# Routing of a fused transformer block: rows of three of four batches normalised inside the last attention round

## The edit

- Rows of batches 0, 1 and 2 are squared on ACT in the last round, at steps 2, 6 and 14 (`row_squares`; the scale 1/sqrt(128) makes the row sum a mean). Their sums run on DVE at steps 5, 9 and 17 (`row_sums`), the power on POOL at steps 8, 12 and 20 (`row_power`: add epsilon, then power), and the scaling on DVE in four half operations of 128x512 elements per batch (`row_scaled`: two by the root, two by `g2`) at every second step from 12 to 34.
- `hf` gets the place of the rotary tables, which the last round doesn't use (`trig_rows`); the squares go to buffers that are free in the last round.
- PE does the transposes of batch 0 ahead of the epilogue's pieces, those of batch 1 and the logits of batch 0 ahead of its first `out`, and the rest after its last. ACT copies the transposed rows of batches 0 and 1 as they come; before those of batch 2 it waits for the end of the epilogue and squares batch 3.
- Batch 3 is normalised after the epilogue as the others were in the round. The top-2 of batches 0 to 2 (`top(0, 3)`) stands on DVE behind the scaling of batch 3, and that of batch 3 follows.
- Gone are the squares on DVE and POOL, the common mean (L1725) and the whole-batch scaling.

```diff
+ROUTE_A = {2: 0, 6: 1, 14: 2}
+ROUTE_SUM = {5: 0, 9: 1, 17: 2}
+ROUTE_P = {8: 0, 12: 1, 20: 2}
+ROUTE_V = {12: (0, 0), 14: (0, 1), 16: (0, 2), 18: (0, 3), 20: (1, 0), 22: (1, 1), 24: (1, 2), 26: (1, 3),
+           28: (2, 0), 30: (2, 1), 32: (2, 2), 34: (2, 3)}
...
+            def row_power(b):
+
+                pool.wait_ge(rt_var, b + 1)
+                pool.tensor_tensor(st4[:, b, 1, :], st4[:, b, 0, :], epsb[:, 1, :], ALU.add).then_inc(eps_in, 1)
+                powers[0] += 1
+                pool.wait_ge(eps_in, powers[0])
+                pool.tensor_tensor(rstd4[:, b, :], st4[:, b, 1, :], mhalf, ALU.pow).then_inc(rt_rstd, 1)
...
+                    if last and s in ROUTE_P:
+                        row_power(ROUTE_P[s])
...
+            def row_squares(b):
+
+                if b >= 2:
+                    act.wait_ge(rt_var, b - 1)
+                act.activation(rsq[b % 2], hres[:, b, :, :], ACT.Square, scale=ROOT).then_inc(rt_sq, 1)
...
             for b in range(B):
+                if b == 2:
+                    act.wait_ge(side_V, start(NKV, "V") + count(EPILOGUE, "V"))
+                    row_squares(3)
                 act.wait_ge(rt_t, b + 1)
...
+            turn_rows(0)
+            for i in range(len(EPILOGUE)):
+                if EPILOGUE[i] == ("out", 0):
+                    turn_rows(1)
+                    logits(0)
+                side(EPILOGUE, i, base, 0, NKV, flat(side_work(NKV - 1)))
+            turn_rows(2)
+            logits(1)
+            logits(2)
+            turn_rows(3)
+            logits(3)
...
+            def row_scaled(b, k):
+
+                h = slice(4 * (k % 2), 4 * (k % 2) + 4)
+                if k < 2:
+                    v.wait_ge(rt_rstd, b + 1)
+                    ins = v.tensor_tensor(hf[:, b, h, 0:D], hres[:, b, h, :], bc_tok(rstd4[:, b, :])[:, h, :], ALU.mult)
+                else:
+                    v.wait_ge(rt_part, b + 1)
+                    ins = v.tensor_tensor(hf[:, b, h, 0:D], hf[:, b, h, 0:D], bc_row(gb2[:, :])[:, h, :], ALU.mult)
+                if k % 2 == 1:
+                    ins.then_inc((rt_part, rt_ready)[k // 2], 1)
```

More of the change, by code:

```diff
@@ L214, in build @@
         empty_no = cst[:, 3 * P + 48 + ETILES + NTT:]
-        trig = sb("trig", [P, 4, S])
+        trig_rows = sb("trig_rows", [P, NTT * DW])
+        trig = trig_rows[:, 0:4 * S].rearrange("p (a n) -> p a n", a=4)
         cosb = trig[:, 0:2, :]
         sinb = trig[:, 2:4, :]
+        hf = trig_rows[:, :].rearrange("p (b j d) -> p b j d", b=B, j=NT)
         identh = sb("identh", [P, P], BF16)
@@ L302, in build @@
         hfT = carve(2 * S).rearrange("p (r n) -> p r n", r=2)
-        hf = carve(NTT * DW).rearrange("p (b j d) -> p b j d", b=B, j=NT)
-        rsq = yg[2:4]
+        rsq = [tiles(arena[:, k * S:(k + 1) * S]) for k in (21, 22)]
         NE = NTT * E
-        oh, cnt, em, ea = (carve(TOPK * NE).rearrange("p (n k e) -> p n k e", k=TOPK, e=E) for _ in range(4))
+        oh, cnt, em, ea = (carve(TOPK * NE, k == 0).rearrange("p (n k e) -> p n k e", k=TOPK, e=E) for k in range(4))
         lg, v8 = (carve(NE).rearrange("p (n e) -> p n e", e=E) for _ in range(2))
@@ L387, in build @@
                                                            sem("b_norm"), sem("ones_set"))
-        rt_sq = sem("rt_squares")
+        rt_sq, rt_part = sem("rt_squares"), sem("rt_scaled")
         rt_var, rt_rstd, rt_ready, rt_t, rt_T, rt_mm, rt_d, rt_e, rt_sum, rt_cnt = (sem(n) for n in (
@@ L723, in _ @@
             pool_round(NKV - 1, 1, False, True)
[L725 to L734, removed]
+            row_power(3)
             pool.wait_ge(e_slot, 1)
@@ L934, in act_round @@
                         norm2_squares(*NORM_A[it][s][1:])
+                    if last and s in ROUTE_A:
+                        row_squares(ROUTE_A[s])
                     if (it, s) in OUT_AT:
@@ L1285, in _ @@
             base = {"V": start(NKV, "V"), "A": start(NKV, "A"), "n": start(NKV)}
-            for i in range(len(EPILOGUE)):
-                side(EPILOGUE, i, base, 0, NKV, flat(side_work(NKV - 1)))
             def turn_rows(b):
                 pe.wait_ge(rt_ready, b + 1)
+                if b == 0:
+                    pe.wait_ge(b_exp, NKV * SPR)
                 if b >= 2:
@@ L1296, in turn_rows, with logits @@
                 last.then_inc(rt_t, 1)
[L1298 to L1301, removed]
+            def logits(b):
                 pe.wait_ge(rt_T, b + 1)
+                dst = psT[:, 0, :] if b == 3 else psO[:, 0, :]
                 for j in range(NT):
                     n = b * NT + j
-                    mm = pe.matmul(psT[:, 0, n * E:(n + 1) * E], hfT[:, b % 2, j * P:(j + 1) * P], rw[:, :],
+                    mm = pe.matmul(dst[:, n * E:(n + 1) * E], hfT[:, b % 2, j * P:(j + 1) * P], rw[:, :],
                                    start=True, stop=True)
                 mm.then_inc(rt_mm, 1)
+            turn_rows(0)
[9 more added lines that the diff above has]
+            logits(3)
             pe.wait_ge(rt_sum, 1)
@@ L1669, in norm2, with row_sums @@
                     norm2_d(c)
+            def row_sums(b):
+                v.wait_ge(rt_sq, b + 1)
+                v.tensor_reduce(st4[:, b, 0, :], rsq[b % 2], AX.X, ALU.add).then_inc(rt_var, 1)
+            def row_scaled(b, k):
[8 more added lines that the diff above has]
+                    ins.then_inc((rt_part, rt_ready)[k // 2], 1)
             def vec_round(it, p, first, last):
@@ L1697, in vec_round @@
                         norm2(*NORM_V[it][s])
+                    if last and s in ROUTE_SUM:
+                        row_sums(ROUTE_SUM[s])
+                    if last and s in ROUTE_V:
+                        row_scaled(*ROUTE_V[s])
             vec_round(0, 0, True, False)
@@ L1712, in _ @@
             v.wait_ge(side_V, start(NKV, "V") + count(EPILOGUE, "V"))
[L1715 to L1723, removed]
@@ L1724, in _ @@
-            v.tensor_copy(hf[:, :, :, D], token_no.rearrange("p (b j) -> p b j", b=B))
[L1725 to L1730, removed]
@@ L1733, in _ @@
[L1733 to L1741, removed]
@@ L1742, in _, with top @@
-            ch(ins)
+            ch = Chain(vecc, 0, 64)
+            row_sums(3)
+            v.tensor_copy(hf[:, :, :, D], token_no.rearrange("p (b j) -> p b j", b=B))
+            for k in range(4):
+                row_scaled(3, k)
+            def top(b0, b1, bank):
+                n0, n1 = b0 * NT, b1 * NT
+                v.wait_ge(rt_mm, b1)
+                ch(v.tensor_tensor(lg[:, n0:n1, :], bank[:, n0 * E:n1 * E].rearrange("p (n e) -> p n e", e=E),
+                                   rbb[:, :].unsqueeze(1).to_broadcast([P, n1 - n0, E]), ALU.add))
+                for n in range(n0, n1):
+                    ins = v.max(v8[:, n, :], lg[:, n, :])
+                ch(ins)
+                if b1 == B:
+                    v.tensor_tensor(sm1[:, :], v8[:, :, 1], v8[:, :, 0], ALU.subtract).then_inc(rt_d, 1)
+                for n in range(n0, n1):
+                    ins = v.max_index(ix[:, n, :], v8[:, n, :], lg[:, n, :])
+                ch(ins)
@@ L1743, in _ @@
+            top(0, B - 1, psO[:, 0, :])
+            top(B - 1, B, psT[:, 0, :])
             ch(v.tensor_copy(ixf, ix[:, :, 0:TOPK]))
```

## What the kernel has to compute

```python
h = x + _attention(_rmsnorm(x, g1), wq, wk, wv, wo)
return h + _moe(_rmsnorm(h, g2), router_w, router_b, w1, w2, w3)

def _rmsnorm(x, g):
    return x * jax.lax.rsqrt(jnp.mean(x * x, axis=-1, keepdims=True) + EPS) * g

# _moe, its routing
logits = xf @ router_w + router_b
vals, idx = jax.lax.top_k(logits, TOPK)
scores = jax.nn.softmax(vals, axis=-1)
```

## The kernel as it stood

| | us |
|---|---|
| median of 3 runs | 1313.04 |
| lowest and highest | 1310.7, 1314.91 |
| the profiled execution: its own time | 1311.32 |
| its span, first to last instruction | 1309.5 |

### Profiler output for the unedited kernel

The page is one execution under the profiler, slowest core; times in us unless marked ns, Lnnn a source line. Parts: engine busy times, 40 slices in busy tenths (PEclk is TensorE's granted clock), DMA queues, the critical chain, the costliest instruction groups (busy, mean ns, idle before and its releaser), DMA issues.

```text
span 1309.5 us, 36076 instructions
## 1 busy us (share of the span) xinstructions
PE 1118.2 (85%) x14984; PEld 839.0 (64%) x14984; DVE 1048.1 (80%) x2168; ACT 870.7 (66%) x1508; POOL 1000.8 (76%) x795
## 2 busy tenths in 40 slices
PE   4979886899999999999999999999999997500981
PEld 2777783466776767767677776776767776500881
DVE  6587765889898898989989889888898875692665
ACT  3656572598888888888889888888888894100330
POOL 3555875599898988989899898898888996236454
PEclk8889997899999999999999999999999998555995
DMA  6250002221221311213112131121211200031793
GB/s 221 47 146 2 2 18 85 70 77 39 69 59 45 77 38 53 63 57 78 38 53 62 42 93 38 54 62 50 69 38 27 62 3 2 0 114 60 221 299 143
DMA packets 49246, 90.84 MB, mean 69 GB/s; under 512 B 8896, under 2 KB 19136, under 8 KB 48832
## 3 DMA queue, kind: packets, MB, share of 16 engines
q1 hardware_dynamic: 46128, 81.21, 21.7%
q0 software_dynamic: 2960, 7.38, 2.2%
HBM read 43.96 MB, written 13.01 MB: 44 GB/s over the span
## 4 chain that ended last, share of the span: by engine, by line
PE 61%; DVE 20%; POOL 7%; issue 4%; SPq 3%; ACT 3%; DMA 2%; POOLq 0%; DVEq 0%; ACTq 0%
PE psT L1131 6%; PE psS L1206 5%; PE psS L1205 5%; PE psS L1227 5%; PE psS L1228 4%; PE psT L1119 4%; PE psS L1229 4%; PE psT L1154 3%; PE psO L1206 3%; PE psO L1205 3%; PE psO L1131 3%; DVE pmax L1609 3%; POOL rows_in L741 2%; PE psO L1119 2%; DVE psT L1586 2%
## 5 line engine op out<-in xcount | busy, mean ns | idle before, releaser
L713 POOL TENSOR_TENSOR probs<-arena,probs 128x512 f16<-128x512 f32 x576 | 656.5, 1162 | 93.0 <-ACT probs L911 90.2
L911 ACT ACTIVATE probs<-arena 128x512 f16<-128x512 f32 x576 | 361.2, 627 | 14.6
L1227 PE MATMUL psS<-vb,probs 128*128 128x65 f16 x2304 | 302.3, 192 | 3.4 <-POOL probs L713 1.2
L1228 PE MATMUL psS<-vb,probs 128*128 128x64 f16 x2304 | 303.6, 194 | 0.0
L1229 PE MATMUL psS<-vb,probs 128*128 128x65 f16 x2304 | 301.7, 192 | 0.0
L923 ACT ACTIVATE arena<-psS 128x512 f32<-128x512 f32 x384 | 225.9, 588 | 94.3 <-PE psS L1206 54.7
L1227 PEld LDWEIGHTS psS<-vb,probs 128*128 128x128 f16 x2304 | 220.1, 97 | 67.3 <-issue 10.5
L1228 PEld LDWEIGHTS psS<-vb,probs 128*128 128x128 f16 x2304 | 215.4, 97 | 50.9
L1609 DVE TENSOR_REDUCE pmax<-psT 128x1 f32<-128x512 f32 (+1 forms) x341 | 218.8, 645 | 26.3 <-PE psT L1134 13.6
L1229 PEld LDWEIGHTS psS<-vb,probs 128*128 128x128 f16 x2304 | 216.7, 98 | 0.0
L1131 PE MATMUL psT<-arena 128*128 128x512 f16 (+3 forms) x507 | 158.1, 330 | 2.7 <-DVE pmax L1611 2.1
(11 more groups left out here) (278 smaller groups left out, 2889.3 us busy)
## 6 DMA issues: line engine op xcount, KB each, us to landing
arena<-arena SPq DMA_DIRECT2D x240, 128.0 KB, 2.4
arena<-w_exp_dram SPq DMA_DIRECT2D x40, 384.0 KB, 4.2
arena<-xnT_d SPq DMA_DIRECT2D x16, 512.0 KB, 3.7
wkv<-w_d SPq DMA_DIRECT2D x16, 352.0 KB, 4.2
rows_in<-arena POOLq DMA_DIRECT2D x1, 2580.0 KB, 20.3
arena<-rows_in SPq DMA_DIRECT2D x40, 64.5 KB, 3.4
arena<-x_dram SPq DMA_DIRECT2D x4, 512.0 KB, 5.2
hres<-x_dram SPq DMA_DIRECT2D x4, 512.0 KB, 4.9
```

Of the source, the lines that this page charges most:

```text
L713: pool.tensor_tensor(pl[:, r, :], pf[:, r, :], ph[:, r, :], ALU.subtract).then_inc(lo_P, 1)
L911: act.activation(ph[:, s % RING, :], pf[:, s % RING, :], ACT.Copy).then_inc(b_hi, 1)
L1227: pe.matmul(dst, high, vb[:, p, j, 0:OW], start=first, stop=False, skip_group_check=True)
L1228: pe.matmul(dst[:, 0:HD], high, vb[:, p, j, HD + 2:VW], start=False, stop=False, skip_group_check=True)
```

## Timing with the edit

Run time went down by 0.85%.

The median of the changed kernel is **1300.66 us** (1299.21 to 1301.45, 4 runs) against 1311.92 for the kernel before (4 runs, one more than above): a ratio of **0.9915**, 95% interval 0.9895 to 0.9935. The forecast was 1302, in a range of 1294 to 1309.

The account below looks back on a forecast made before the run. The prediction took POOL to bound the last round and a serial chain to follow the last `out`. Round +10.6, epilogue +1.2 and tail -20.8 gave -9.0 on the profiled 1311.32, so 1302 us, range 1294 to 1309.

Parts of the forecast that it names:

- The bound: Last round: POOL has no room and ends the attention, so added work there delays its end, +10.6 us in sum.
- squares: Last round: ACT squares at steps 2 and 6 delay POOL 0.81 each, 1.6 us; the third is hidden.
- powers: Last round: three add-and-power pairs on POOL cost 1.89 us each, uncovered, +5.7 us.
- terms 4 and 5: Last round: POOL, once behind, runs at 1.119 instead of 1.153 (-0.9 us); its 0.76 wait goes (-0.8 us).
- Term 3: Last round: twelve half scalings on DVE, two SBUF operands each, cost POOL 0.42 us apiece, +5.0 us.
- The rival built on it: Last round: full exclusion on SBUF access, each half costs POOL 0.70 us; 1305.7, or 1308.5 with low clock; 15%.
- The epilogue: Up to the last `out`: added transposes and logits on PE cost +1.2 us, depending on its clock, bounds -2.3 and +4.0.
- From the last addition to the cast: Routing tail: one batch instead of four at 1.2 GHz, 16.8 us against 37.6, so -20.8 us.
- The slower rival: Last round: the clock falls and PE becomes the bound, +22.4 us, 1324.7; 4%.
- the condition of 40% of the stretch: Last round: PE's low clock decides only if it holds in over 40% of that stretch (9.0 / 22.4).
- the cheaper round: Last round: halves by `g2` may leave POOL alone, giving back 2.5 or 5.0 us; 1292 to 1300; 20%.
- the hidden work that is not hidden: Routing tail: the first 24 top-2 rows come behind the last logits, 5.5 us, 1307.8; 6%.

Follow-up runs that it names:

- statistics go early: Against the changed kernel, squares, sums and powers of batches 0 to 2 move from the last round to rounds 10, 11 and 13; 1293.55 us.
- the kernel with the sums: Against the changed kernel, the twelve half scalings of batches 0 to 2 are replaced by row sums of the same size; 1293.97 us.
- the kernel with the squares early: Against the changed kernel, only squares and sums of batches 0 to 2 move to rounds 10, 11 and 13, powers stay; 1299.67 us.
- the top-2 late: Against the changed kernel, one added wait holds the top-2 of batches 0 to 2 until batch 3's logits are there; 1302.85 us.
- the kernel with the rows behind `out`: Against the changed kernel, transposes of batches 0 and 1 and logits of batch 0 move behind the last `out` piece; 1303.71 us.

## Looking back

### Why the prediction was right

- **The bound.** It held that POOL ends the last round and that nothing covers what is put there. The stretch grew by 11.0 against 10.6, and three experiments took the terms out one by one: halves 5.5 (forecast 5.0), squares 1.6 (1.6), and what is left for powers when the statistics go early, 7.2 - 1.6 = 5.6 (5.7). They add up to 12.7; the 1.7 by which the round grew less is what terms 4 and 5 gave back (0.9 and 0.8). POOL has no wait left before its last two low halves, and in the kernel with the sums 15 low halves take 16.80, which is 1.117 a step.
- **Term 3** was right in size and short in mechanism. It said that DVE's own time stays at 0.72. It does not: where POOL never rests, the half scalings lasted up to 1.65 us. The rule named there, from the Trainium skill (SBUF — State Buffer, Who interferes with whom), says that the second of the two stands still until the first is done; the rows at 1066.70, 1066.78 and 1067.82 agree that it goes in both directions, but the second low half lost only 0.45 of the 0.60 in which the half scaling was still running. What the rule alone would have mis-sized is POOL's loss: 0.46 a half, not the 0.70 that the half lasts alone. The rival built on it (8.4 us) is excluded by the sums for halves.
- **The epilogue** was mis-sized by 2.2: +1.2 forecast, -1.0 measured, inside the bounds -2.3 and +4.0. The mechanism was the one expected: the clock fell at 1104.0 and came back ahead of the `out` pieces. DVE's first read came 3.55 us behind POOL's end instead of 2.08, and the last addition ended 3.68 behind its last read instead of 6.11: +1.5 and -2.4. The prediction had both amounts (1.5 for a low clock at the start, 2.6 for the pieces at 2.4 GHz), and "low at the start and up again later" makes about -1 of them; its +1.2 is a value between the bounds that doesn't follow from that order. Runs with the same epilogue lie between 12.0 and 14.0, so this term is also one that a single profile gives to about 1 us.
- **From the last addition to the cast** 16.2 against 16.8. Sum, power and half scalings of batch 3 were done 2.4, 4.4 and 7.0 us behind the last addition (forecast 2.4, 4.4 and 7.1). The step that failed is "PE then still has the transposes of batch 2 and two batches of logits ... and is free at 8.1": at 2.4 GHz PE was done by 4.0 (1120.86 + 1.95 - 1118.81) and waited 3.11 for DVE. It cost nothing, as PE's clock was low again for batch 3 and its steps took 1.97 and 3.58, near the 1.95 and 3.42 of the forecast. The 1.41 that DVE then waited is what a higher clock could have given at most, by estimate; the prediction had 2.0. The top-2 of 5.5 us was hidden as forecast; late, it costs 5.5.
- **The slower rival**, a lower clock in the last round, did show for a moment: between 1073 and 1083 the granted clock was 0.83 on average, so 1.2 GHz for a part of it, with PE busy 7.76 of 10 us. DVE waited 1.4 and 1.1 us for PE there. POOL had no gap in that time, so it cost nothing; the condition of 40% of the stretch was far off.
- Two rivals, the cheaper round and the hidden work that is not hidden, fell with the experiments on halves and top-2.
- **The number.** The prediction took 9.0 off the profiled execution; the profile after shows 12.1 less. The 3.1 more are 2.2 in the epilogue, 0.6 behind it and 0.9 ahead of round 1, less 0.4 in the round and 0.2 behind the cast. The profiled execution was the lowest of the four; that their median, 1300.66, lies only 1.3 from the forecast is in part luck.

### What to carry to other kernels

Work that is moved off a serial tail is paid for on the engine that paces the stage it goes to: look for gaps in that engine's own timeline, not at the busy share of the engine that executes the work. Here the tail gave 21.4 us and the round took 11.0 of it back; squares, sums and powers in rounds where POOL waits cost 0.3 each, which alone gave another 6 us by the ratios (0.9915 to 0.9868 of 1310). Half scalings are not hidden as well there: four in round 14 cost 0.9. A VectorE operation with two operands in SBUF, as the half scalings here, takes POOL's time too, 0.46 of its own 0.68 us where POOL never rests, so put it where POOL has ended.

### What the runs showed of the hardware that was not expected

What a half scaling costs beside POOL's power hangs on which of the two starts first, by the four cases in these traces. A half that starts while a power of 128x8 elements runs costs neither side anything: twice in the kernel with the squares early, once in that with the top-2 late (0.67 to 0.68 us on DVE, 1.64 on POOL). In the kernel with the rows behind `out` a power started just behind a half, and took 2.12:

```profile
1084.60 0.68 DVE L1706 TENSOR_TENSOR trig_rows<-hres,rstd 128x512 f32<-128x512 f32 x1
1084.65 2.12 POOL L721 TENSOR_TENSOR rstd<-st,cst 128x8 f32<-128x8 f32 x1
```

A half beside the short epsilon addition lengthened that from 0.20 to between 0.64 and 0.75. And an ACT square of 1.05 us between an exponential and its high half cost 0.79 on POOL in the last round, close to the 0.81 of the earlier trace rows, so about a quarter of it doesn't show.
